# Slot tables of a mixture-of-experts kernel: exchanging the held and the passed operand of the one-hot products, with a copy and a transpose behind them

## The diff under test

The operands of the slot product change places. Before, TensorE held a block of `onehot` (112 x 128) and 36 columns of `moves` passed through; the sum lay in PSUM as 128 slots x 36. After, it holds 36 columns of `moves` and 128 columns of `onehot` pass; the sum lies as 36 x 128. Two operations and two waits are new for each expert. VectorE copies the 36 x 128 sum to SBUF at f = 12. TensorE turns it by one transpose into other columns of the same PSUM bank at f = 13, and the copy to `slot` and the work on the indices now stand at f = 14 instead of 13. The early id table of expert 0 (`early_product`) is left as it was.

```diff
+        slot_cols = sb("slot_cols", [CAPT * 4, 128])
...
+        cols_copied, slots_turned = sem("slot_cols_copied"), sem("slots_turned")
...
+            def slot_copy(e):
+                dve.wait_ge(slot_mm, GROUPS * (e + 2))
+                nc.vector.tensor_copy(slot_cols[:], psI[0:CAPT * 4, 0:128]).then_inc(cols_copied, 1)
+
             def slot_ids(e):
...
-                dve.wait_ge(slot_mm, GROUPS * (e + 2))
+                dve.wait_ge(slots_turned, e + 1)
...
-                then(nc.vector.tensor_copy(slot[:], psI[:, 0:CAPT * 4].rearrange("p (a v) -> p a v", v=4)), 1)
+                then(nc.vector.tensor_copy(slot[:], psI[:, 128:128 + CAPT * 4].rearrange("p (a v) -> p a v", v=4)), 1)
...
-                if f == 3 + GROUPS + 2:
+                if f == 3 + GROUPS + 1:
+                    slot_copy(e)
+                if f == 3 + GROUPS + 3:
                     slot_ids(e)
...
                 for t in range(GROUP):
-                    mm = nc.tensor.matmul(psI[:, 0:CAPT * 4], onehot[:, q % 2, t, :],
-                                          moves[:, q * GROUP + t].rearrange("p a v -> p (a v)"),
-                                          start=q == 0 and t == 0, stop=q == GROUPS - 1 and t == GROUP - 1, skip_group_check=True)
+                    mm = nc.tensor.matmul(psI[0:CAPT * 4, 0:128], moves[:, q * GROUP + t].rearrange("p a v -> p (a v)"),
+                                          onehot[:, q % 2, t, :], start=q == 0 and t == 0, stop=q == GROUPS - 1 and t == GROUP - 1, skip_group_check=True)
                 mm.then_inc(slot_mm, 1)
+
+            def slot_turn(e):
+                pe.wait_ge(cols_copied, e + 1)
+                nc.tensor.transpose(psI[:, 128:128 + CAPT * 4], slot_cols[:], T["ident"][0:CAPT * 4, 0:CAPT * 4]).then_inc(slots_turned, 1)
...
+                    if n == 0 and f == 5 + GROUPS:
+                        slot_turn(0)
...
+                    if k == 1 and e + 1 < E and f == 5 + GROUPS:
+                        slot_turn(e + 1)
```

## The program it belongs to

```python
for e in range(N_EXPERTS):
    mask = topk_experts == e
    gate = jnp.sum(jnp.where(mask, topk_probs, 0.0), axis=-1)
    has = jnp.any(mask, axis=-1)
    g_masked = jnp.where(has, gate, -jnp.inf)
    vals, idx = jax.lax.top_k(g_masked, cap)
    g = jnp.where(jnp.isfinite(vals), vals, 0.0)
    xe = xf[idx]
    h = jax.nn.relu(xe @ W1[e]) @ W2[e]
    y = y.at[idx].add(g[:, None] * h)
```

## Baseline

| | before |
|---|---|
| median of 3 runs | 2175.95 us (2173.24 to 2176.39) |
| the profiled execution | span 2172.0 us |
| mean granted TensorE clock | 0.981 of full speed |
| TensorE matmul busy | 2062.6 us, 95% of the span, 11782 instructions |
| TensorE weight load busy | 1833.1 us, 84% |
| VectorE busy | 1011.9 us, 47% |
| ScalarE / GpSimd busy | 730.3 us (34%) / 487.7 us (22%) |
| chain of waits that ended last | TensorE 67%; psH 32%, psY 32%, `psI` of L1615 1%; VectorE 1% |
| products into `psI`, L1615 | 256 of them, 35.8 us busy (mean 254 ns) |

### Its profile

The page is one execution under the profiler, slowest core; times in us unless marked ns, Lnnn a source line. Parts: engine busy times, 40 slices in busy tenths (PEclk is TensorE's granted clock), DMA queues, the critical chain, the costliest instruction groups (busy, mean ns, idle before and its releaser), DMA issues.

```text
span 2172.0 us, 30447 instructions
## 1 busy us (share of the span) xinstructions
PE 2062.6 (95%) x11782; PEld 1833.1 (84%) x11782; DVE 1011.9 (47%) x2255; ACT 730.3 (34%) x1768; POOL 487.7 (22%) x533
## 2 busy tenths in 40 slices
PE   3699999999975999999999999999999999999997
PEld 3688888888854998999889989988988998988996
DVE  4677887788657534224322433342233353234221
ACT  3557656675622323113211321231123132123110
POOL 1354645555441111100110110110011111011100
PEclk9899999999996999999999999999999999999999
DMA  5112211221024424203310431250134134124111
GB/s 140 59 33 84 83 51 49 66 83 51 18 70 138 112 48 135 60 12 96 108 29 14 127 88 14 67 147 16 14 87 127 29 108 119 16 65 111 29 15 16
DMA packets 95533, 148.39 MB, mean 68 GB/s; under 512 B 7920, under 2 KB 49312, under 8 KB 95376
## 3 DMA queue, kind: packets, MB, share of 16 engines
q1 hardware_dynamic: 79632, 109.36, 15.6%
q0 software_dynamic: 15744, 36.71, 9.3%
HBM read 110.66 MB, written 35.39 MB: 67 GB/s over the span
## 4 chain that ended last, share of the span: by engine, by line
PE 67%; DVE 1%; issue 1%; POOL 0%; POOLq 0%; ACT 0%; DVEq 0%
PE psH L1559 32%; PE psY L1559 32%; PE psX L1573 1%; PE psI L1615 1%; DVE w_lo L1040 0%; PE psI L1605 0%; POOL out_dram L1375 0%; POOLq L1297 0%; DVE moves L1433 0%; DVE onehot L1441 0%; DVE psH L1511 0%; DVE hT_lo L1537 0%; DVE ys L1481 0%; DVE ys L1066 0%; DVE eq_t L1424 0%
## 5 line engine op out<-in xcount | busy, mean ns | idle before, releaser
L1537 DVE SCALAR_TENSOR_TENSOR hT_lo<-psH,hT_hi 128x384 fp32r<-128x384 f32 (+1 forms) x384 | 209.8, 546 | 932.7 <-ACT hT_hi L1400 932.7
L1400 ACT ACTIVATE hT_hi<-psH 128x384 fp32r<-128x384 f32 (+1 forms) x384 | 185.2, 482 | 1120.2 <-PE psH L1559 1120.2
L1559 PE MATMUL psH<-xgT_hi,w_hi 128*128 128x384 f32 (+2 forms) x1536 | 484.8, 316 | 4.6 <-issue 4.2
L1559 PE MATMUL psH<-xgT_hi,w_lo 128*128 128x384 f32 (+2 forms) x1536 | 484.3, 315 | 1.9 <-issue 1.9
L1559 PE MATMUL psH<-xgT_lo,w_hi 128*128 128x384 f32 (+2 forms) x1536 | 482.8, 314 | 3.4 <-issue 3.4
L1559 PE MATMUL psY<-w_hi,hT_hi 128*128 128x512 f32 (+1 forms) x1002 | 403.7, 403 | 0.9 <-issue 0.8
L1559 PE MATMUL psY<-w_hi,hT_lo 128*128 128x512 f32 (+1 forms) x1002 | 394.5, 394 | 0.0
L1559 PE MATMUL psY<-w_lo,hT_hi 128*128 128x512 f32 (+1 forms) x1002 | 394.3, 393 | 0.0
L1559 PEld LDWEIGHTS psH<-xgT_hi,w_hi 128*128 128x128 f32 x1536 | 290.6, 189 | 30.3 <-issue 13.8
L1559 PEld LDWEIGHTS psH<-xgT_lo,w_hi 128*128 128x128 f32 x1536 | 290.8, 189 | 15.2
L1559 PEld LDWEIGHTS psH<-xgT_hi,w_lo 128*128 128x128 f32 x1536 | 290.6, 189 | 3.5 <-issue 3.5
(11 more groups left out here) (186 smaller groups left out, 2877.0 us busy)
## 6 DMA issues: line engine op xcount, KB each, us to landing
stage<-in_L_ffn_W_dram SPq DMA_DIRECT2D x128, 512.0 KB, 4.5
x_sb<-in_x_dram SPq DMA_DIRECT2D x8, 896.0 KB, 5.6
x_res<-in_x_dram SPq DMA_DIRECT2D x8, 896.0 KB, 5.4
out_dram<-x_res SPq DMA_DIRECT2D x8, 896.0 KB, 4.8
xn_rows<-xn SPq DMA_DIRECT2D x8, 896.0 KB, 4.8
c_sb<-in_ctx_dram SPq DMA_DIRECT2D x16, 375.0 KB
out_dram<-zrow SPq DMA_DIRECT2D x9, 256.0 KB, 4.1
xg<-xn_rows,gid POOLq DMA_INDIRECT x72, 3.6
```

The source lines that it names most:

```text
L1400: nc.scalar.activation(hT[0][:, f % 2, 0:m], psH[f % 2][:, 0:m], ACT.Relu).then_inc(h_hi, 1)
L1537: nc.vector.scalar_tensor_tensor(out=hT[1][:, f % 2, 0:m], in0=psH[f % 2][:, 0:m], scalar=0.0, in1=f32(hT[0][:, f % 2, 0:m]), op0=ALU.max, ...
L1559: mm = nc.tensor.matmul(out, stationary(a, c), moving(b, c), start=first and c == chunks[0] and j == 0, stop=last and c == chunks[-1] and ...
```

## Expected

TensorE was taken to bound the expert stage. Slot groups would save likeliest 8 us, eight transposes add 1 to 1.5 us, and nothing else counts: -7 us, so 2169 us, range 2160 to 2178.

## Timing with the edit

New time over old: 0.9984, so close to no change.

| | before | after |
|---|---|---|
| median | 2174.84 us (13 runs, 2172.41 to 2176.96) | 2172.41 us (13 runs, 2166.62 to 2175.55) |
| ratio after / before | | 0.9984, 95% interval 0.9976 to 0.9992 |
| span of the profiled execution | 2172.0 us | 2168.6 us |
| mean granted TensorE clock | 0.981 | 0.984 |

The kernel is faster by 0.16% (0.08 to 0.24%), about 3.5 us, which is also the difference of the means; the medians lie 2.4 us apart. The forecast was 7 us.

A forecast was written before the change was run, and what follows sets the result against it.

The forecast's parts named there:

- TensorE bounds the stage: Expert stage: TensorE is busy 95% of the span, so its time taken out of a group comes off nearly one for one.
- The load of 128 held columns sets the pace: Slot products: loading 128 held columns, not passing 36, sets the 0.11 us each; afterwards 0.06 to 0.09 us.
- The saving of a group: Four slot products take 0.3 to 0.4 us instead of 0.45; over 64 groups 3 to 10 us, likeliest 8.
- The strongest way to the other side: Slot products passing 128 columns might run at quarter rate, 0.22 us each, ending near 2204 us; chance of slower 0.12.
- The price of a turn: Eight added transposes of the slot sums: 0.1 to 0.2 us each with the weight load behind, 1 to 1.5 us.
- Nothing else on the path: Eight short VectorE copies and indices one step later, needed only by step 8 of the next block: no added time.

## Afterwards

### Why the prediction was right in its direction and twice too large

**Main cause of the outcome.** Exchanging the operands takes 0.145 us out of each of 64 groups of slot products, 9.3 us in all, on the engine that sets the end. The eight new transposes give back 3.0 us of it. That leaves 6.3 us. The kernel became 3.5 us faster by its times (0.08 to 0.24%, which is 1.7 to 5.2 us); repeated beside other runs it became 5.2 us faster (0.14 to 0.34%, 3.0 to 7.4 us). Between two kernels that both have the transposes, holding the 36 columns instead of the 128 took 9.4 us off the mean time (2181.5 to 2172.0 us, ten runs each), as the steps say. What is missing from 6.3 us comes with the transposes: gaps of TensorE at the ends and starts of blocks, which end shortly after a fetch of instructions. Why their sum grows is open.

**TensorE bounds the stage: right.** A slot group is the four one-hot products of a step; time taken out of it came off the step in full. No step with a slot group got a new wait; ahead of these products TensorE waited 0.3 us in both kernels.

**The load of 128 held columns sets the pace: right, and shown by itself.** After the change the later products of a group start 0.060 us apart instead of 0.112. With groups of four added to the changed kernel, whose result nobody reads, 36 held and 36 passed columns went at 35 ns, 36 x 128 at 60, 128 x 36 and 128 x 128 at 112, and 36 x 256 at 114. The pace is the larger of load and pass, not their sum. The Trainium skill, "TensorE: Matmul & The Clock Gate", section "LDWEIGHTS (loading the stationary operand)", puts the time of a load in ns at the number of its columns divided by 1.2; an estimate by it is 107 ns for 128 columns and 30 ns for 36. The traces agree, with 112 ns where 128 columns were held and 36 or 128 passed, and 35 ns where 36 were held and 36 passed.

**The saving of a group, 0.05 to 0.15 us and likeliest 8 us in all: slightly too small.** It is 9.3 us. The prediction took 0.06 to 0.09 us for a product and added 0.05 us per group for weights of the output products (`psY`) that hide badly behind short products. The products start 0.06 us apart. The late weights are there, but they were there before too, and more so: behind a slot group the second psY product starts 0.28 us after the first in the median, where 0.23 us is usual, and before the change it was 0.31 us. In the groups that were added as a test it was 0.31 to 0.32 us behind products that pass 36 columns, 0.28 to 0.29 us behind 128 and 0.23 to 0.24 us behind 256. So passing 128 columns instead of 36 made this smaller, where the prediction had it as a cost.

**The strongest way to the other side, products that pass few columns running at a quarter of the rate: did not happen.** 128 passed columns took 60 ns, not 0.22 us.

**The price of a turn, 0.1 to 0.2 us: the first step that failed.** It is 0.37 us, 3.0 us in all instead of 1 to 1.5. The prediction counted one load and one short product for each of the eight new transposes (turns). But this transpose spans 36 partitions, and its neighbours 112 to 128. In the trace the turn's load starts 0.20 us after the last psH product instead of under it, and psY's load 0.18 us after the turn. With the same transpose over 96 partitions, 60 of them zeros, and the same wait ahead of it, both loads are hidden again, a turn costs 0.10 us, and the kernel took 2169.71 us, 0.36% (0.23 to 0.48%) less than the kernel before. Adding the turns alone to the kernel before cost 0.18% (0.07 to 0.28%), 3.9 us. The trace of before showed the sign of it in attention: the four transposes over 8 partitions start together with their first load, and so does the 128-partition product behind them. The Trainium skill, "TensorEngine Tiling (Array Packing)", section "Key Properties", says that "Changing tiling mode (not just tile) drains the TensorE". The 0.27 us for the way in and out (0.37 less 0.10) are what such a drain would look like, and the traces agree that far; that the mode is what changes, no trace shows, nor at how many partitions between 36 and 96 the cost ends. Holding 36 columns instead of 128 over the same 112 partitions had no such cost: the first slot product starts 0.174 us after a psH product with 36 held and 0.173 us with 128.

**Nothing else on the path: the second step that failed.** The prediction had no term for what the change does away from its own steps. The prediction said that copies, later indices and their waits do not lie on the path, and no row shows them there; but steps without slot products or turns sum to 1160.1, 1161.8 and 1161.9 us in three traces that have no turn, and to 1165.2, 1166.8, 1165.5 and 1167.2 us in four that have turns. The waits of TensorE after 690 us in the kernel after (line, releaser: us, times, longest) are these, and the last line here is the first of them in the kernel before:

```profile
PE psH L1567 <- issue: 12.7, 13, 2.1
PE psY L1567 <- DVE hT_lo L1545: 1.9, 1, 1.9
PE psY L1567 <- issue: 0.8, 1, 0.8
PE psI L1623 <- DVE onehot L1443: 0.3, 1, 0.3
...
PE psH L1559 <- issue: 8.3, 7, 3.4
```

"issue" is a gap without a releaser: no engine and no transfer of data was being waited for. They lie nearly all where a block ends or the next one starts. In all seven traces the product behind each gap of over 0.7 us (the one put down to `hT_lo` too) starts 1.2 to 1.6 us after the end of a packet in the DMA queue that the profile names "instruction", where only 2 to 3% of all products start so; the gaps are waits for the fetch of the program, as far as traces can show it. That their places go with TensorE's program is shown: waits on counts long reached, put where the turns would be so that the program is exactly as long, took away the gaps of 2.3 and 3.7 us at blocks 8 and 18, put gaps of 1.8 and 1.6 us at blocks 13 and 16 and made one at block 15 grow from 1.7 to 2.9 us. The changed kernel has gaps at these three places. The time stayed at 1.0002 (0.9993 to 1.0011) of before. Why the other steps of the kernels with turns are still 3 to 5 us longer than with these waits alone stays open; gaps of over 0.7 us make up 1.8 to 4.4 us of it. The timed runs put the loss lower: the change has 2.8 and 1.1 us less gain than its two prices say (6.3 against 3.5 and 5.2), the 96-partition form 0.7 us less (8.5 against 7.8), and the turns alone cost 0.9 us more (3.9 against 3.0). Only the first of these four lies outside its interval, so the timed runs do not settle the size of the loss.

**The range and the time.** 2160 to 2178 us held 2172.41, but this range also held the time of the kernel before. The forecast of a gain was right, and so was its source. The saving was 1 us too small and the turns 1.5 to 2 us too cheap, which nearly cancel, so that the prices give 6.3 us where 7 were forecast; that is luck. The gaps had no term, and with them the gain was 3.5 us.

### What to carry to other kernels

For products with few columns on one side, hold the side with fewer columns: in these runs products followed each other at the larger of load and pass, so a pair of 128 and 36 went at 60 ns with 36 held and at 112 ns with 128 held. The next product may lose up to 0.08 us behind a short pass. Before a small transpose or product is put between large ones, see how many partitions its neighbours span: padding 36 partitions to 96 with zeros made it cheaper, not dearer, by 0.27 us each. In a program of straight code with branches, a few instructions more can move gaps of 2 to 4 us to other places (look for a packet of the instruction queue that ends shortly before the gap does), so price a change by its own steps first and take the rest from several executions.

### What the runs showed of the hardware that I had not expected

- A transpose over 36 partitions between products over 128 costs 0.37 us in its step; over 96 partitions it costs 0.10 us. Small transposes over 8 partitions in attention show the same wait on the way in and out.
- Products with 36 held and 36 passed columns start 35 ns apart inside a group.
- Three waits per expert table on counts long reached, in each branch, took away two gaps of 2.3 and 3.7 us and made two of 1.8 and 1.6 us elsewhere, without a change of the time (ratio 1.0002).
- Every one of the 66 gaps of over 0.7 us between two products ended 1.2 to 1.6 us after a packet of the instruction queue did.
